# Normalised rows and their maxima of a quantised feed-forward, computed inside the turns of the cross-attention before it

### Which function is being tuned?

```python
x = x + _L2_xattn_ref(_layernorm(x), ctx, ctx, ...)     # 16 heads, 64 keys, softmax
x = x + _L2_ffn_ref(_layernorm(x), clip_x, clip_down, w_gate, w_up, w_down)

def _act_fake_quant(x, clip_factor):
    scale = sigmoid(clip_factor) * max(abs(x)) / 127     # one maximum of the whole tensor
    return clip(round(x / scale), -128, 127) * scale

def _L2_ffn_ref(x, ...):
    xq = _act_fake_quant(x, clip_x[0])
    h = _act_fake_quant(silu(xq @ gate.T) * (xq @ up.T), clip_down[0])
    return h @ down.T
```

### What was edited?

Four operations a tile are placed in the cross-attention's turns, for the third layer alone: on GpSimd the bias -mean x rstd, on ScalarE the normalised row, on VectorE its largest absolute value; the first block of `l2_ffn` keeps only the maximum of the 16 maxima and its spreading. There is one turn more.

```diff
-AHEAD = 8
+AHEAD = 9
 # cross_attention, ScalarE
+                def next_row(m):
+                    k = m.it + m.b * TILES
+                    act_.wait_ge(s.bias_ready.sem, s.bias_ready.at(m.it, m.k))
+                    nc.scalar.activation(rows.c_all[:, k, :], e.x[:, k, :], ACT.Identity, scale=e.rstd[:, k:k + 1], bias=rows.less_mean[:, k:k + 1])\
+                      .then_inc(s.row_copied.sem, 1)
                 def step(behind):
                     behind(exp, 3)
                     behind(copy_probsT, 4)
                     behind(copy_c, 1)
                     behind(copy_oT, 4)
                     behind(normal, 0)
                     behind(copy_qT, 1)
+                    if rows:
+                        behind(next_row, 8)
 # VectorE
+                def largest(m):
+                    k = m.it + m.b * TILES
+                    v.wait_ge(s.row_copied.sem, s.row_copied.at(m.it, m.k))
+                    v.tensor_reduce(rows.amax[:, k:k + 1], rows.c_all[:, k, :], AX.X, ALU.max, apply_absolute_value=True)\
+                     .then_inc(s.h_max.sem, 1)
                 def step(behind):
                     behind(subtract, 3)
                     behind(stats, 6)
                     behind(add, 5)
                     behind(denominators, 3)
                     behind(maxima, 2)
+                    if rows:
+                        behind(largest, 8)
 # GpSimd, in rstd
+                    if rows:
+                        p.wait_ge(s.ln_rstd.sem, s.ln_rstd.at(m.it, m.k))
+                        less = rows.less_mean[:, k:k + 1]
+                        pool.link(p.tensor_tensor(less, e.mean_var[:, k, 0:1], e.rstd[:, k:k + 1], ALU.mult))
+                        p.tensor_scalar(less, less, -1.0, None, ALU.mult).then_inc(s.bias_ready.sem, 1)
 # l2_ffn, first block
-            @block.scalar
-            def _(act_):
-                act_.wait_ge(s.norm_ready.sem, s.norm_ready.at(0))
-                for k in range(BY_ACT):
-                    c = nc.scalar.activation(c_all[:, k, :], e.x[:, k, :], ACT.Identity, scale=e.rstd[:, k:k + 1], bias=less_mean[:, k:k + 1])
-                c.then_inc(s.c_ready.sem, 1)
-
             @block.vector
             def _(v):
                 dve.begin(v)
-                v.wait_ge(s.ln_rstd.sem, s.ln_rstd.base)
-                v.scalar_tensor_tensor(less_mean, e.mean_var[:, :, 0], -1.0, e.rstd[:], ALU.mult, ALU.mult).then_inc(s.norm_ready.sem, 1)
-                for k in range(BY_ACT, ALL_TILES):
-                    c = v.tensor_scalar(c_all[:, k, :], e.x[:, k, :], e.mean_var[:, k, 0:1], e.rstd[:, k:k + 1], ALU.subtract, ALU.mult)
-                dve.link(c)
-                v.tensor_reduce(amax[:, BY_ACT:], c_all[:, BY_ACT:, :], AX.X, ALU.max, apply_absolute_value=True)
-                v.wait_ge(s.c_ready.sem, s.c_ready.at(0))
-                dve.link(v.tensor_reduce(amax[:, 0:BY_ACT], c_all[:, 0:BY_ACT, :], AX.X, ALU.max, apply_absolute_value=True))
-                v.tensor_reduce(one[:], amax[:], AX.X, ALU.max).then_inc(s.max_ready.sem, 1)
+                v.wait_ge(s.h_max.sem, s.h_max.base)
+                v.tensor_reduce(one[:], rows.amax[:], AX.X, ALU.max).then_inc(s.max_ready.sem, 1)
```

More of the change, by code:

```diff
@@ L234, in build @@
                 x3 = Xattn(e, early, "L3_", False, x2)
-                l2_xattn(e, x2, moe)
-                l2_ffn(e, ffn, x3)
+                rows = NextRows(e, early, x3.c_all)
+                l2_xattn(e, x2, rows, moe)
+                l2_ffn(e, ffn, x3, rows)
                 l3_xattn(e, x3)
@@ L2988, in take_values, with __init__, cross_attention @@
             ready.then_inc(s.v_ready.sem, 1)
-AHEAD = 8
-def cross_attention(e, name, biased, sink, given, *following):
+AHEAD = 9
+class NextRows:
+    def __init__(self, e, ctx, c_all):
+        sb = memory(e, ctx, "next_rows")
+        self.c_all, self.amax = c_all, sb("amax", [P, ALL_TILES])
+def cross_attention(e, name, biased, sink, given, *following, rows=None):
     nc, s, ps = e.nc, e.s, e.ps
@@ L3013, in cross_attention @@
         less_mean = sb("less_mean", [P, ALL_TILES])
+        if rows:
+            rows.less_mean = sb("next_less_mean", [P, ALL_TILES])
         probs = sb("probs", [P, BATCH, XH, CTX])
@@ L3030, in cross_attention @@
                s.mixT_psum, s.mixT_ready, s.out_psum, s.x_done, s.ln_var, s.ln_rstd,
-               s.q_psum, s.q_ready) + ((s.bias_added,) if biased else ())
+               s.q_psum, s.q_ready) + ((s.bias_added,) if biased else ()) + ((s.bias_ready, s.row_copied, s.h_max) if rows else ())
         begin(2, *two)
@@ L3259, in cross_attention, with l2_xattn, l2_ffn @@
         end(TILES, *two)
-def l2_xattn(e, given, *following):
-    cross_attention(e, "L2_", True, False, given, *following)
+def l2_xattn(e, given, rows, *following):
+    cross_attention(e, "L2_", True, False, given, *following, rows=rows)
 def l3_xattn(e, given):
     cross_attention(e, "L3_", False, True, given)
-def l2_ffn(e, ffn, following):
+def l2_ffn(e, ffn, following, rows):
     nc, s, ps = e.nc, e.s, e.ps
@@ L3280, in l2_ffn @@
         w_gu = sb("scratch", [P, 2 * QCH, D])
-        amax = sb("amax", [P, ALL_TILES])
         one = sb("one_max", [P, 1])
@@ L3295, in l2_ffn @@
         gate = w_gu[:, 2 * BATCH:2 * BATCH + QCH, :]
-        BY_ACT = 9
-        less_mean = w_gu[:, 0, 0:ALL_TILES]
-        begin(1, s.max_ready, s.maxima_turned, s.maximum_spread, s.allreduce, s.norm_ready, s.c_ready)
+        begin(1, s.max_ready, s.maxima_turned, s.maximum_spread, s.allreduce)
         with nc.Block(no_gpsimd_drain=True) as block:
@@ L3334, in _ @@
                 p.memset(h[:, QCH - 1, :, :], 0.0)
-        end(1, s.max_ready, s.maxima_turned, s.maximum_spread, s.allreduce, s.norm_ready, s.c_ready)
+        end(1, s.max_ready, s.maxima_turned, s.maximum_spread, s.allreduce)
         class Pair:
```

### Where does the old version spend its time?

One profiled execution on the slowest core, in us unless ns is written; L12 is line 12 of the kernel. 1 busy time (PEld: TensorE's weight loads), 2 busy tenths in 40 slices (PEclk: granted clock), 3 DMA queues, 4 the chain that ended last, 5 costly groups with the idle time before them and its releaser, 6 DMA issues. The chain is left out here.

```text
span 1527.5 us, 28307 instructions
## 1 busy us (share of the span) xinstructions
PE 1344.3 (88%) x9282; PEld 1059.4 (69%) x9283; DVE 990.9 (65%) x2640; ACT 758.9 (50%) x1810; POOL 527.0 (35%) x593
## 2 busy tenths in 40 slices
PE   6878999999999999999999898889846699469993
PEld 4656787777787787787787656767534377459993
DVE  4367667667667777777776575469778589552223
ACT  2234655656656655655655635137556566223331
POOL 4322222222222232232332206625653444135551
PEclk9979999999999999999999999999977599879997
DMA  8000000000000100000000554370010000111224
GB/s 339 10 1 1 1 1 1 0 1 0 1 29 1 39 1 1 0 0 0 0 1 1 215 203 152 118 290 38 1 43 6 0 2 1 56 41 65 65 67 172
DMA packets 29790, 74.96 MB, mean 49 GB/s; under 512 B 7799, under 2 KB 13192, under 8 KB 27900
## 3 DMA queue, kind: packets, MB, share of 16 engines
q1 hardware_dynamic: 22876, 55.63, 9.7%
q0 software_dynamic: 6816, 18.14, 3.7%
HBM read 54.41 MB, written 20.88 MB: 49 GB/s over the span
## 5 line engine op out<-in xcount | busy, mean ns | idle before, releaser
L1151 PE MATMUL banks<-l_ffn_in_wqkv,l_ffn_hT 128*128 128x512 f32 x384 | 178.3, 601 | 0.0
L1234 PE MATMUL banks<-l_ffn_h2T,l_ffn_in_w 128*128 128x128 f32 x1408 | 175.7, 277 | 0.0
L1234 PEld LDWEIGHTS banks<-l_ffn_h2T,l_ffn_in_w 128*128 128x128 f32 x1408 | 167.0, 192 | 7.3 <-issue 5.7
L1363 ACT ACTIVATE l_ffn_work<-l_ffn_work,l_ffn_att_bias 128x256 f32<-128x256 f32 x256 | 126.4, 495 | 70.3 <-DVE l_ffn_att_bias L1519 70.3
L1392 ACT ACTIVATE l_ffn_gate<-banks,l_ffn_layer_cols 128x128 f32<-128x128 f32 x160 | 51.7, 364 | 184.0 <-PE banks L1234 170.8
L1085 POOL TENSOR_TENSOR l_ffn_rden_wide<-l_ffn_att_rden,ones 128x512 f32<-128x512 f32 x32 | 33.2, 1039 | 251.3 <-DVE l_ffn_att_rden L1530 251.3
L1151 PEld LDWEIGHTS banks<-l_ffn_in_wqkv,l_ffn_hT 128*128 128x128 f32 x384 | 68.1, 190 | 71.7 <-issue 71.6
L1242 PE MATMUL banks<-l_ffn_in_w,l_ffn_ff 128*128 128x256 f32 (+1 forms) x384 | 104.5, 388 | 0.0
L3240 POOL TENSOR_TENSOR L__probs<-L__probs,L__rec 128x1024 f32<-128x1024 f32 x32 | 60.8, 1901 | 91.6 <-DVE L__rec L3203 91.6
L1090 POOL TENSOR_TENSOR l_ffn_rstd<-l_ffn_ve,neg_half 128x1 f32<-128x1 f32 x32 | 20.2, 630 | 208.6 <-DVE l_ffn_ve L1556 208.6
L1400 ACT ACT_TABLE_LOAD x68 | 87.2, 1283 | 1.2
(11 more groups left out here) (460 smaller groups left out, 3288.7 us busy)
## 6 DMA issues: line engine op xcount, KB each, us to landing
l_plan_rows<-l_plan_pairs SPq DMA_DIRECT2D x16, 512.0 KB, 7.8
l_ffn_in_w<-in_L_w SPq DMA_DIRECT2D x2, 4096.0 KB, 17.6
l_ffn_in_down<-in_L_down SPq DMA_DIRECT2D x1, 4096.0 KB, 13.2
l_plan_pairs<-l_plan_rows SPq DMA_DIRECT2D x4, 1024.0 KB, 17.5
l_plan_table<-l_plan_rows SPq DMA_DIRECT2D x8, 512.0 KB, 2.9
l_ffn_in_wqkv<-in_L_wqkv SPq DMA_DIRECT2D x1, 3072.0 KB, 15.9
l_ffn_in_w<-in_L_w SPq DMA_DIRECT2D x4, 640.0 KB, 14.2
x_res<-in_x SPq DMA_DIRECT2D x4, 512.0 KB, 5.3
```

Source lines behind the costliest of these rows:

```text
L1151: mm = pe.matmul(ps[:, (Q, K, V)[n], :], hT[:, m.b, m.odd, ch, 1 - ch:P + 1 - ch], wqkv[:, bass.ds(m.layer, 1), ch, n * INNER:(n + 1) * IN ...
L1234: mm = pe.matmul(ps[:, HIDDEN[pair], to:to + P], w1[:, ch, at:at + P], h2T[:, ch, m.b, :], start=(j % 2, n, ch) == (0, 0, 0), stop=ch == D ...
L1363: ex = nc.scalar.activation(work[:, m.b, slot, :], work[:, m.b, slot, :], ACT.Exp, bias=bias[:, m.b, slot:slot + 1], scale=-1.0, accum_out ...
```

### What were the times without the change?

| what | us |
|---|---|
| time, median of 3 runs (lowest, highest) | 1541.35 (1540.04, 1544.03) |
| profiled execution, its time / its span | 1529.31 / 1527.5 |
| one turn of the third layer's cross-attention, exponential to exponential (1076.99 to 1082.03) | 5.04 |
| last addition of the attention into the rows | starts 1106.28 |
| rows on ScalarE (9) and VectorE (7) | 4.53 and 3.71 |
| maxima on VectorE, of 7 and of 9 tiles | 2.02 and 2.54 |
| first scaling of the quantised feed-forward on GpSimd | starts 1119.26 |

### Faster or slower?

Run time went up by 0.62%.

| | before | after |
|---|---|---|
| time, median of 5 runs, us | 1541.35 (1540.04 to 1545.02) | 1553.05 (1550.23 to 1554.61) |
| ratio, 95% interval | | 1.0062 (1.0044 to 1.0080) |
| span of the profiled execution, us | 1527.5 | 1548.4 |

The kernel is slower by 0.62%, about 9.6 us (0.0062 x 1541.35; by its interval 6.8 to 12.3 us). The two medians lie 11.7 us apart, inside that interval.

A forecast was written before the change was run, and what follows sets the result against it. The prediction took a ring of waits in the cross-attention's turns, no single engine being full, as the bound: 13.3 us added, 4.3 saved, 9.0 slower, 1550.3 us, 8 times in 10 between 1545.5 and 1554.5.

The forecast's parts named there:

- a ring of waits: Cross-attention turns: exponential to next tile's subtraction, which releases the next exponential, sets the pace at about 5.03 us a turn.
- a turn of about 6.5 us: Cross-attention: row, maximum (about 0.3) and subtraction (1.23) in sequence add 1.45 us a turn; nine full turns cost 13.0, a tenth 0.3.
- duration of a row: ScalarE, last in its turn: a normalised row takes about 0.6 us, ending 4.94 us after the exponential began.
- the stage saves 4.3 us behind the attention: Between attention and feed-forward: rows and reductions leave, the stage begins some 1.9 us later, scaling starts 4.3 us earlier.
- the queue of loads sets the end of the block: Feed-forward's first block: load issues still take 4.66 us, ending near 1114.5; scaling starts near 1115.0.
- The way to the other side: Row ready for VectorE: maxima cost 0.25 us each, 2.5 in all; stage gives back up to 6.5; 1537.4 us; faster 0.07.

### Why was the prediction right in its cause and its size, and where single terms were off?

**The main cause, shown.** The change made VectorE wait, in each turn of the cross-attention, for a row that ScalarE normalises as the last thing of the same turn, and VectorE's subtraction, which feeds the next exponential, stands behind that wait. The turn went from 5.04 to 6.51 us, nine times, and a tenth grew by 0.18: 13.4 us, against 2.7 us won behind the attention. That makes 10.75 in the stage, from the first exponential of this attention to the first scaling of the feed-forward, and 1.0062 (1.0044 to 1.0080) in the timed kernel. Let VectorE take each maximum one turn later, all work kept, and the turn is 5.16 us and the kernel 1541.93 us against 1544.48 for the kernel before in the same comparison (0.9986, 0.9968 to 1.0004), no longer slower. With the row moved forward in ScalarE's turn instead, it is 5.16 as well. With the rows in the turns but the maxima left to the block behind them, it is 5.04.

**Forecast: no engine is full in the turns, a ring of waits sets their pace.** The first half isn't what the profile shows: TensorE is busy for 24.00 of 24.00 us before the change (1046 to 1070), though the ends of its pipelined products are modelled, so it had next to nothing to spare. The second half is right. The ring's steps on ScalarE and VectorE, from the start of one to the start of the next, make up the whole turn: exponential 1.09 us, sum 1.25, reciprocal 0.17, scores' maxima 1.27, subtraction 1.26, together 5.04. None of them waits for TensorE, and the row's maximum put between the last two, without a wait, lengthened the turn by its own 0.12.

**Forecast: a turn of about 6.5 us, nine of them, 13.3 us in all with a short tenth.** Measured 6.51, nine, and 13.44. The ring of waits was read rightly: the prediction followed both engines' orders of instructions, found where in the turn the row would end (4.94 us after the exponential began; it ends at 1068.28, 4.89 after), and added the maximum and the subtraction. Its duration of a row, about 0.6 us, holds: 0.60 in the turns, and before the change 0.585 (median) for ScalarE's nine in a row, 4.53 us together. The Trainium skill, *ScalarE: Activation LUTs*, "What ACT_TABLE_LOAD costs", gives 280 ns and 0.833 ns an element for an activation with a pointer as bias, about 93 ns more for a second pointer, and an overlap of about 93 ns between two in a row; that comes to an estimate of 586 ns for one row of 256 elements with scale and bias by pointer, and of 4.53 us for nine in a row, and the trace agrees with its 0.585 and 4.53.

**Forecast: the stage saves 4.3 us behind the attention.** This is the term that was mis-sized: it saved 2.69. The block itself got shorter by more than forecast, 6.68 us against 6.2 (from 11.37 to the 5.2 that lie between the forecast's 1109.8 and 1115.0), because SyncE's queue took 4.09 us from its first issue to the end of its last and not 4.66. But the block began 3.99 us later in relation to the last exponential, and not 1.9. Of that, 2.79 lie behind the last addition (1.61 us from it to the first load issue before, 4.40 after): statistics, GpSimd's bias, the row and the maximum follow each other over three engines, and a maximum also stands between addition and statistics. The other 1.20 lie ahead of it, and were not foreseen at all. Some 1.0 of them go with TensorE, which ran part of the attention's tail at half clock: from the last exponential to the last tile's projection products it was 7.97 us before (1097.14 to 1105.11) and 8.98 after (1120.67 to 1129.65). The other 0.2 come behind these products, where the addition stood behind a maximum and the statistics on VectorE.

**Forecast: the queue of loads sets the end of the block.** Right: VectorE's chain ended at 1138.20 (1137.98 + 0.22), the last issue at 1139.50, the scaling began at 1140.10; with the issues moved out of the block the scaling began 1.44 us earlier, though most of that was given back later.

**The way to the other side, in which VectorE finds the row ready.** In this kernel it never did in the nine full turns (nine waits, 11.3 us). The forecast for that case was a stage 4 us shorter: 2.5 lost in the turns, up to 6.5 won behind them. With the maxima one turn later a maximum costs 0.12 us rather than 0.25, so the turns lose 1.1, but the rest wins only 3.3, and the stage is 2.2 shorter. With the row moved forward the turns lose 1.2 and the stage wins nothing (97.89 against 97.70): TensorE ran the attention's tail at half clock, and the last addition came 3.0 us later behind the last exponential than before the change. Only with the maxima one turn later and the load issues moved out of the block as well did the stage come near the forecast, 3.6 shorter (94.08).

Taken together, the stage grew by 10.75 us where 9.0 were forecast, and the timed kernel by 9.6. That the timed figure lies nearer to the forecast is no merit of it: the interval of the timed ratio reaches from 6.8 to 12.3 us, the stage is the better measure, and it was 1.75 us worse than forecast, nearly all of it in the saving.

### What carries over to other kernels?

Work put into another stage's idle time costs what its *waits* do to the ring there, not what it takes: follow each engine's order through one turn and ask at which point the new result is ready and at which point the next engine stops for it. If both ends stand in the same turn, put the consumer one turn later (here 1.35 us a turn for one more turn of depth), or move the producer forward. Here either took the loss away; a gain over the kernel before isn't shown to come from the stage. And when work leaves a short stage, look at what else ran in it: here nine load issues took over as its end.

### What did the runs show of the hardware?

TensorE's granted clock fell from 2.4 to 1.2 GHz in the attention's tail, and that was not foreseen. The stretches of the kernel after (columns: stretch, its length, busy time and instructions of PE, PEld, DVE, ACT, POOL, granted clock, share of the DMA engines, GB/s):

```profile
1115.46:1120.67 5.21, 2.63 (x29) 1.62 (x26) 4.89 (x9) 2.83 (x4) 2.45 (x3) 1.00 0.02 5
1120.67:1123.50 2.83, 1.17 (x21) 0.66 (x19) 2.28 (x5) 2.06 (x3) 0.73 (x4) 1.00 0.00 0
1123.50:1127.50 4.00, 3.60 (x12) 2.84 (x12) 1.36 (x4) 0.81 (x3) 3.61 (x7) 0.57 0.00 0
1127.50:1132.00 4.50, 1.78 (x20) 1.05 (x20) 1.84 (x6) 2.81 (x5) 2.28 (x8) 1.00 0.00 0
```

Ahead of the fall TensorE had been busy for 2.63 of 5.21 us and 1.17 of 2.83, and its four projection products, 1.13 us at the full clock, took 2.08 there. Inside the third stretch the granted clock reads 0.50 in each microsecond from 1124 to 1127. The kernel before ran the same part of the tail at 1.00, as its stretches here show, and so did the kernel with only the rows in the turns:

```profile
1097.10:1100.20 3.10, 1.38 (x23) 0.87 (x21) 2.75 (x8) 2.29 (x3) 0.74 (x2) 1.00 0.00 0
1100.20:1103.00 2.80, 2.22 (x12) 1.53 (x12) 1.08 (x4) 0.14 (x2) 2.64 (x5) 1.00 0.00 0
```

With the maxima one turn later, the load issues moved or not, the projection products took 2.08 us as well, and the clock was 0.73 over four microseconds of the tail. With the row moved forward it stayed at half from 1115 on:

```profile
1111.00:1115.00 4.00, 2.07 (x24) 1.34 (x23) 3.30 (x9) 2.83 (x4) 1.96 (x4) 0.78 0.00 0
1115.00:1119.00 4.00, 3.56 (x12) 2.69 (x12) 0.42 (x1) 0.41 (x1) 3.44 (x11) 0.50 0.00 0
1119.00:1123.00 4.00, 2.85 (x20) 1.76 (x20) 0.93 (x3) 2.81 (x6) 1.94 (x7) 0.50 0.01 2
```

There the last exponential and the last addition lie 12.15 us apart (1111.19 to 1123.34), against 9.14 before the change and 10.34 after it. The Trainium skill, *TensorE: Matmul & The Clock Gate*, "What's actually happening", puts the gate's state down to how busy the engine has been of late. The trace agrees only in part: TensorE was about half idle right ahead of each fall, but it was so at the same place in the kernel before (1.38 of 3.10 us), whose clock didn't fall. Why nearly the same tail keeps the full clock in two kernels and loses it in four wasn't tried and stays open: each is known from one profiled execution.
